# Making a quarter of the message gates in the second attention phase, and weighing 4 of 16 visits on VectorE in the first, in a graph kernel on one core

## Chip, cores and metric

The kernel runs on one core of a Trainium2 chip. The metric is the device time of one execution in microseconds, from three runs of each kernel on the same chip; lower is better.

## What is computed

A graph has 12,500 nodes with 256 features and 200,000 edges, sorted by their target, with 64 attributes each. Two graph attention layers of four heads come first, then a layer of gated messages. Cut to what matters here:

```python
def gat_conv(h, src, dst, W, al, ar, residual):
    feat = (h @ W).reshape(N, H, D)
    e = leaky_relu(el[src] + er[dst])
    ex = exp(e - segment_max(e, dst)[dst])
    a = ex / segment_sum(ex, dst)[dst]
    rst = segment_sum(feat[src] * a, dst)
    ...
gate = sigmoid(silu(rbf @ W1 + b1) @ W2 + b2)
msg = gate * h[src]
aggr = segment_sum(msg, dst)
```

The gate depends on the edge's attributes `rbf` alone, not on any node. So it can be made before the nodes are known.

## The kernel before, in words

Edges are cut into blocks of 128, nodes into tiles of 128. A **visit** is one block of edges against one tile of nodes. There are 104 turns (`NI`) of `U` = 16 visits, the same in both attention phases and in the message phase. Everything that a turn loads has two buffers, `p` = 0 and 1. The phases follow each other: set-up, nodes projected, `attend` (layer 1), nodes projected again, `attend` (layer 2), `renew_nodes`, `pass_messages`, `finish_nodes`. Each is a block in which every engine runs its own list, written out by hand; they meet at semaphores.

**`attend`, one turn i.** GpSimd gathers the rows of 16 visits of a later turn (L957), each pair of visits only once `summed` says that the buffer's old rows are used. ScalarE takes two exponentials (`weights`, L1028 and L1029) as soon as VectorE has `diff`, then multiplies each visit's rows by its four heads' weights, four copies with a scale per visit (L1039), and tells `weighed` after each visit. TensorE sums each visit by a one-hot product (`sums`, L1004) into one of four PSUM banks, and VectorE adds the bank to the accumulator (`add`, L1136; L1132 for visit 0). Between these, TensorE and VectorE prepare the weights of turn i+1 in steps (`prepare`). TensorE's steps come behind the sums of visits 5, 6, 7, 9, 11 and 15: the transposition L976 (it waits for the gathers), 16 small products L982, then L987, L990, L993 with L994, and L997. VectorE's steps come behind the additions of visits 0, 4, 5, 6, 8, 10, 12 and 14: scans at L1071, the carry at L1078, `spread` at L1093, and `diff` at L1107 behind the addition of visit 10. VectorE's four one-hots (L1054) come behind visits 1, 2, 3 and 13.

**`pass_messages`, one quad of four visits.** TensorE transposes two pairs of attribute blocks (`turn`, L1418), VectorE copies the result to SBUF (L1521), TensorE makes the first products (`first`, L1428), ScalarE four SiLUs (L1481), TensorE the second products with the bias (`second`, L1441 and L1443, once for c = 0 and once for c = 1), ScalarE a Tanh for each (L1488), VectorE the gated rows (`weigh`, L1529), TensorE the sums (L1451), VectorE the additions (L1547). The order on TensorE is written out two quads ahead:

```python
turn(q + 2, ...)
second(q + 1, 0, s + 1)
sums(q, p, s, 0)
first(q + 2)
second(q + 1, 1, s + 1)
sums(q, p, s, 1)
```

## Time and profile before

| | us |
|---|---|
| three runs | 9014.81, 9005.1, 9012.79 (median 9012.79) |
| profiled execution, its own time | 9013.89 |
| its span in the trace | 9012.2 |
| first attention phase, first to last sum | about 550 to 2830 |
| second attention phase | about 3080 to 5315 |
| message phase | 5615 to 8646 |
| finish | to 9012 |

Busy over the span: PE 6943.0 (77%), DVE 5661.9 (63%), POOL 5209.3 (58%), ACT 4835.1 (54%). These shares are means over phases with different bounds, so they are to be read phase by phase. "Idle before" and "<-" in a row tell how long the engine had nothing to do and what released it. A row marked x4 merges four instructions. One product of 32-bit numbers stands as two MATMUL records.

### The profile page before, as it was taken

The numbers are of one execution on the slowest core, as the hardware profiler recorded it, in microseconds if no ns is written. First come the engines' busy times: TensorE is split into PE (matmuls) and PEld (weight loads), VectorE is DVE, ScalarE is ACT, GpSimd is POOL, SyncE is SP. The second block draws the span as 40 slices with busy tenths as digits, with TensorE's granted clock in tenths as the row PEclk, the third lists the DMA queues.
The fourth block names the chain that finished last, engine by engine and source line by source line (L and its number), as shares of the span: only waits on it lengthen the run. The fifth ranks groups of instructions, "written<-read, shape, count | busy, mean of one in ns | idle before, by whom it ended". The sixth has DMA issues, their size and how long they took to land. (4 is left out here: it accounts for less than half of the span.)

```text
span 9012.2 us, 168073 instructions
## 1 busy us (share of the span) xinstructions
PE 6943.0 (77%) x31426; PEld 4860.8 (54%) x31427; DVE 5661.9 (63%) x16641; ACT 4835.1 (54%) x17083; POOL 5209.3 (58%) x5301
## 2 busy tenths in 40 slices
PE   0557777777776477778777740999999999999989
PEld 0434444444444344444444420777777777777778
DVE  4357777777776577777777777555555555555533
ACT  0347777777774277777777764333333333333322
POOL 1057777777774377777777742555555555555520
PEclk8766666677767767766777665999999999999999
DMA  3235555555553344444444455333333333333333
GB/s 57 94 111 146 150 146 151 147 150 147 151 146 119 108 130 129 130 128 130 130 130 127 130 149 175 89 93 92 91 90 91 94 91 92 91 90 92 94 99 111
DMA packets 752416, 1061.75 MB, mean 118 GB/s; under 512 B 451804, under 2 KB 540938, under 8 KB 750682
## 3 DMA queue, kind: packets, MB, share of 16 engines
q0 software_dynamic: 266736, 753.44, 29.9%
q1 hardware_dynamic: 485562, 307.90, 12.5%
q14 instruction: 28, 0.23, 0.0%
q8 instruction: 10, 0.16, 0.0%
q10 hardware_dynamic: 80, 0.02, 0.0%
HBM read 976.45 MB, written 137.16 MB: 124 GB/s over the span
## 5 line engine op out<-in xcount | busy, mean ns | idle before, releaser
L957 POOL DMA_INDIRECT attend_G<-table,attend_index x3392 | 3391.3, 1000 | 1167.1 <-issue 862.5
L1004 PE MATMUL attend_psP<-attend_G,attend_hot 128*128 128x260 f32 x6656 | 2824.9, 557 | 554.9 <-DVE all_acc L1136 176.4
L1039 ACT ACTIVATE attend_G<-attend_G 128x64 f32<-128x64 f32 x13312 | 3199.9, 334 | 6.8
L1398 POOL DMA_INDIRECT messages_G<-h,messages_index x1696 | 1663.5, 981 | 1390.7 <-PE messages_psP L1451 1013.7
L1004 PEld LDWEIGHTS attend_psP<-attend_G,attend_hot 128*128 128x128 f32 x6656 | 1535.1, 262 | 1166.3 <-ACT attend_G L1039 708.7
L1443 PE MATMUL messages_psG<-messages_W,messages_hidden 128*128 128x256 f32 x6672 | 1673.6, 380 | 0.0
L1136 DVE TENSOR_TENSOR all_acc<-all_acc,attend_psP 128x260 f32 x3120 | 1313.2, 421 | 191.5 <-DVE all_acc L1136 54.0
L1443 PEld LDWEIGHTS messages_psG<-messages_W,messages_hidden 128*128 128x128 f32 x6672 | 1145.0, 192 | 188.4 <-issue 0.3
L1529 DVE SCALAR_TENSOR_TENSOR messages_G<-messages_gate,messages_G 128x512 f32<-128x512 f32 x834 | 583.2, 699 | 939.4 <-ACT messages_gate L1488 939.4
L1488 ACT ACTIVATE messages_gate<-messages_psG 128x512 f32<-128x512 f32 x834 | 498.0, 597 | 1223.5 <-PE messages_psG L1443 1221.0
L1481 ACT ACTIVATE messages_hidden<-messages_psH,messages_b 128x256 f32<-128x256 f32 x1672 | 654.7, 474 | 627.4 <-PE messages_psH L1428 627.4
L1547 DVE TENSOR_TENSOR all_acc<-all_acc,messages_psP 128x256 f32 x1664 | 697.6, 419 | 296.3 <-DVE messages_G L1529 176.7
L1451 PE MATMUL messages_psP<-messages_G,messages_hot 128*128 128x256 f32 x3328 | 854.5, 380 | 0.0
L1028 ACT ACTIVATE attend_shrink<-attend_old 1x4 f32<-1x4 f32 x210 | 42.9, 204 | 1252.9 <-DVE attend_diff L1107 1252.9
L1451 PEld LDWEIGHTS messages_psP<-messages_G,messages_hot 128*128 128x128 f32 x3328 | 634.1, 191 | 84.1
L1054 DVE TENSOR_TENSOR attend_hot<-all_col,attend_local_c 128x512 f32<-128x512 f32 x840 | 576.0, 686 | 0.0
L1428 PE MATMUL messages_psH<-messages_rbfT,messages_W 64*128 64x256 f32 x3344 | 475.8, 403 | 88.9 <-DVE messages_rbfT L1521 88.9
L976 PE MATMUL attend_psA<-all_ident,attend_G 128*64 128x128 f32 x210 | 83.4, 397 | 515.9 <-DMA attend_G<-table,attend_index 513.3
L1441 PE MATMUL messages_psG<-messages_b_wide,messages_ones_wide 128*128 128x256 bf16 x1668 | 459.8, 276 | 2.4 <-ACT messages_hidden L1481 2.4
L1428 PEld LDWEIGHTS messages_psH<-messages_rbfT,messages_W 64*128 64x128 f32 x3344 | 290.8, 187 | 251.7 <-issue 213.9
L1418 PE MATMUL messages_psX<-all_ident,messages_rbf 128*128 128x128 f32 x836 | 160.3, 274 | 303.3 <-DMA messages_rbf<-attr 303.3
L976 PEld LDWEIGHTS attend_psA<-all_ident,attend_G 128*64 128x64 f32 x210 | 30.2, 144 | 616.1 <-issue 616.1
(221 smaller groups left out, 6510.9 us busy)
## 6 DMA issues: line engine op xcount, KB each, us to landing
attend_local_b<-local_row SPq DMA_DIRECT2D x212, 512.0 KB
attend_G<-table,attend_index POOLq DMA_INDIRECT x3392
messages_rbf<-attr SPq DMA_DIRECT2D x1696, 32.0 KB
attr<-in_edge_attr_dram SPq DMA_DIRECT2D x104, 480.0 KB
messages_G<-h,messages_index POOLq DMA_INDIRECT x1696
table<-project_row POOLq DMA_DIRECT2D x48, 520.0 KB, 3.5
h<-project_h POOLq DMA_DIRECT2D x24, 512.0 KB, 3.2
renew_hin<-h SPq DMA_DIRECT2D x24, 512.0 KB, 3.8
```

Source lines behind the costliest of these rows:

```text
L957: pool.indirect_dma_start(G[:, p, u, :], None, M.table, bass.IndirectOffsetOnAxis(index[:, p, u:u + 1], 0))\
L1004: pe.matmul(psP[:, u % BANKS, 0:ROW], hot[:, p, u, :], G[:, p, u, :], start=True, stop=True).then_inc(summed, 1)
L1039: ins = act.activation(row, row, ACT.Copy, scale=G[:, p, u, h * HW + D:h * HW + HW])
L1054: dve.tensor_tensor(hot[:, p, part, :], K.col[:, :].unsqueeze(1).broadcast_to([P, U // 4, P]), local_c[:, p, part].unsqueeze(2).broadcast_ ...
L1136: ins = dve.tensor_tensor(s, s, psP[:, u % BANKS, 0:ROW], ALU.add)
L1398: pool.indirect_dma_start(G[:, p, u, :], None, M.h3, bass.IndirectOffsetOnAxis(index[:, p, u:u + 1], 0))\
L1428: mm = pe.matmul(psH[:, n, m * 2 * P:(m + 1) * 2 * P], W1[rows, m * P:m * P + P], rbfT[rows, :], start=True, stop=True)
L1443: mm = pe.matmul(out, hidden[:, s % 2, m, e:e + P], W2[:, m, :], start=False, stop=(m == 1))
L1451: pe.matmul(psP[:, c, k, :], hot[:, p, s * Q + v, :], G[:, p, s * Q + v, :], start=True, stop=True).then_inc(summed, 1)
L1481: ins = act.activation(hidden[:, s, m, n * 2 * P:(n + 1) * 2 * P], psH[:, n, m * 2 * P:(m + 1) * 2 * P], ACT.Silu, bias=b1[:, m:m + 1])
L1529: dve.scalar_tensor_tensor(G[:, p, u:u + 2, :], gate[:, c, :, :], 1.0, G[:, p, u:u + 2, :], ALU.add, ALU.mult)\
L1547: dve.tensor_tensor(a, a, psP[:, c, v % 2, :], ALU.add).then_inc(added, 1)
```

## The change

In the **first attention phase** `OWN` is 12. ScalarE weighs visits 0 to 11; VectorE weighs 12 and 13 in one instruction of 128x512 behind the addition of visit 7, and 14 and 15 in another behind that of visit 9. `sums` waits for the one or the other.

In the **second attention phase** ScalarE still weighs all 16, and the gates of the first four visits of each turn are made there: SP loads four attribute blocks per turn, TensorE transposes them behind the sum of visit 0, VectorE copies behind the addition of visit 1, TensorE makes the first products behind the sum of visit 3, ScalarE the four SiLUs behind visit 6, TensorE the second products behind the sums of visits 8 and 10, ScalarE a Tanh behind visits 14 and 15, and SP stores 128 x 1024 gates to DRAM.

In the **message phase** the first quad of each turn (s = 0) has no `turn`, `first`, `second`, SiLU or Tanh; one load per turn brings its gates (`early`). ScalarE does both Tanhs ahead of the next SiLUs at a turn's last quad. In both attention phases the products L982, L993, L994 and L997 share one PSUM bank (`psE`), where they had three. The diff, cut to this:

```diff
-        psR = ps("psR", [P, 512])
-        psS = ps("psS", [P, 512])
-        top_p, old_p, keep_p = psR[:, 0:R], psR[0:1, P:P + R], psS[:, 0:2 * H]
+        top_p, old_p, keep_p = psE[:, 3 * R:4 * R], psE[0:1, 4 * R:5 * R], psE[:, 5 * R:5 * R + 2 * H]
...
+        OWN = U - U // 4 if gates is None else U
+        PAIR = 2
...
+            def attributes(i, p):
+                sp.load(blocks, block_r[:, bass.ds(i * U, QUAD)])
+                for v in range(QUAD):
+                    b = sp.snap(blocks[v], min_val=0, max_val=S.EB - 1)
+                    sp.dma_start(rbf[:, p, v, :], M.attr[bass.ds(b * P, P), :]).then_inc(rbf_up[p], 16)
...
                     tables(i + 2, p)
+                    if gates is not None:
+                        sp.wait_ge(gate_turned, i + 1)
+                        attributes(i + 2, p)
+                        sp.wait_ge(gates_up, 2 * i + 4)
+                        sp.dma_start(M.gates[bass.ds(i * P, P), :], gate[:, p, :, :].rearrange("p v f -> p (v f)"))\
+                            .then_inc(gate_stored[p], 16)
...
             def sums(i, p, u):
-                pe.wait_ge(weighed, i * U + u + 1)
+                if u < OWN:
+                    pe.wait_ge(weighed, i * OWN + u + 1)
+                else:
+                    pe.wait_ge(weighed_dve, i * ((U - OWN) // PAIR) + ((u - OWN) // PAIR + 1))
...
                         sums(i, p, u)
+                        if gates is not None:
+                            if u == 0:
+                                gate_turn(i, p, j)
+                            if u == 3:
+                                gate_first(i)
+                            if u in (8, 10):
+                                gate_second(i, (u - 8) // 2)
...
-                    for u in range(U):
+                    for u in range(OWN):
...
-                        if u == U - 1:
+                        if gates is not None:
+                            if u == 6:
+                                silus(i)
+                            if u >= OWN - 2:
+                                tanh(i, p, j, u - (OWN - 2))
+                        if u == OWN - 1:
                             weights(i + 1, 1 - p)
...
+            def weigh(i, p, u):
+                if u == OWN:
+                    dve.wait_ge(weights_up, i + 1)
+                rows = heads_of(p, u, PAIR)
+                dve.tensor_tensor(rows[:, :, 0:D], rows[:, :, 0:D], rows[:, :, D:HW].broadcast_to([P, PAIR * H, D]), ALU.mult)\
+                    .then_inc(weighed_dve, 1)
...
+            weigh_after = {7: OWN, 9: OWN + PAIR} if OWN < U else {}
...
                         add(i, p, u)
+                        if gates is not None and u == 1:
+                            gate_copy(i)
+                        if u in weigh_after:
+                            weigh(i, p, weigh_after[u])
...
                         q = j * (2 * U // Q) + (p * (U // Q) + s)
-                        ahead = p * (U // Q) + s + 2
-                        turn(q + 2, ahead // (U // Q) % 2, ahead % (U // Q), j + 1 if ahead >= 2 * (U // Q) else j)
-                        second(q + 1, 0, s + 1)
+                        n1, n2 = computed(j, p, s + 1), computed(j, p, s + 2)
+                        if n2:
+                            turn(n2.number, n2.p, n2.s, n2.j)
+                        if n1:
+                            second(n1.number, 0, n1.slot)
                         pe.wait_ge(hot_up, q + 1)
                         sums(q, p, s, 0)
-                        first(q + 2)
-                        second(q + 1, 1, s + 1)
+                        if n2:
+                            first(n2.number)
+                        if n1:
+                            second(n1.number, 1, n1.slot)
                         sums(q, p, s, 1)
...
-        attend(nc, S, K, M, er3, acc, 2)
+        attend(nc, S, K, M, er3, acc, 2, gates=(V1, b1, V2, b2))
```

`gate_turn`, `gate_first`, `gate_second`, `silus`, `tanh` and `gate_copy` hold the same instructions as `turn`, `first`, `second`, `silus`, `gates` and VectorE's `turn` of the message phase, with semaphores of their own. `computed` gives nothing for s = 0 and a running number for the other three quads.

## Rows read from the trace of the kernel before

**Rows 1.** Windows: length; PE, PEld, DVE, ACT, POOL busy (instructions); granted clock; DMA; GB/s.
```profile
750.00:2750.00 2000.00, 1503.24 (x5303) 900.82 (x5303) 1458.68 (x5212) 1469.20 (x6141) 1471.26 (x1489) 0.70 0.53 149
...
3250.00:5250.00 2000.00, 1543.42 (x5440) 930.12 (x5439) 1496.60 (x5351) 1504.82 (x6289) 1508.68 (x1529) 0.70 0.47 129
...
6000.00:8250.00 2250.00, 2198.28 (x11878) 1722.55 (x11878) 1228.98 (x2499) 863.00 (x1877) 1225.35 (x1248) 1.00 0.35 92
```

**Rows 2.** Waits in total: first attention phase (750 to 2750), second (3250 to 5250).
```profile
ACT attend_shrink L1028 <- DVE attend_diff L1107: 527.8, 93, 7.1
...
POOL attend_G L957 <- issue: 386.5, 1269, 0.3
```

**Rows 3.** Timeline, ScalarE and VectorE, one turn of the second phase: start, us, engine, work.
```profile
4032.59 0.20 ACT L1028 ACTIVATE attend_shrink<-attend_old 1x4 f32<-1x4 f32 x1 [4.54 <-DVE attend_diff L1107]
...
4039.66 0.43 DVE L1136 TENSOR_TENSOR all_acc<-all_acc,attend_psP 128x260 f32 x1
...
4042.81 0.40 DVE L1071 TENSOR_TENSOR_SCAN attend_run<-attend_apart,attend_psA 64x128 f32<-64x128 f32 x1
...
4049.07 0.43 DVE L1136 TENSOR_TENSOR all_acc<-all_acc,attend_psP 128x260 f32 x1 [0.21 <-DVE all_acc L1136]
...
4052.94 0.20 ACT L1028 ACTIVATE attend_shrink<-attend_old 1x4 f32<-1x4 f32 x1 [4.51 <-DVE attend_diff L1107]
```

**Rows 4.** The same turn on TensorE: small products L976, L987, L990, L993.
```profile
4042.07 0.30 PE L976 MATMUL attend_psA<-all_ident,attend_G 128*64 128x128 f32 x1 [1.16 <-DMA attend_G<-table,attend_index]
...
4045.96 0.27 PE L987 MATMUL attend_psA<-attend_ends,all_head_of 64*4 64x32 f32 x2
...
4048.19 0.42 PE L990 MATMUL attend_psA<-attend_around,all_rows_of 4*64 4x32 f32 x2
...
4050.96 0.34 PE L993 MATMUL attend_psR<-all_ident,attend_top 64*128 64x64 f32 x1 [0.32 <-DVE attend_top L1097]
```

**Rows 5.** Windows, second part of that turn, columns as in rows 1.
```profile
4043.00:4056.00 13.00, 12.60 (x45) 7.98 (x44) 9.71 (x40) 8.46 (x36) 9.89 (x11) 0.50 0.38 102
```

**Rows 6.** Timeline, message phase.
```profile
7006.03 1.14 PE L1428 MATMUL messages_psH<-messages_rbfT,messages_W 64*128 64x256 f32 x8 [0.45 <-DVE messages_rbfT L1521]
...
7007.10 0.28 PE L1441 MATMUL messages_psG<-messages_b_wide,messages_ones_wide 128*128 128x256 bf16 x1
...
7007.19 1.57 ACT L1481 ACTIVATE messages_hidden<-messages_psH,messages_b 128x256 f32<-128x256 f32 x4 [1.83 <-PE messages_psH L1428]
...
7009.06 1.03 PE L1451 MATMUL messages_psP<-messages_G,messages_hot 128*128 128x256 f32 x4
...
7009.92 0.38 PE L1418 MATMUL messages_psX<-all_ident,messages_rbf 128*128 128x128 f32 x2
...
7011.90 0.42 DVE L1521 COPY messages_rbfT<-messages_psX 128x256 f32<-128x256 f32 x1
...
7014.21 1.56 ACT L1481 ACTIVATE messages_hidden<-messages_psH,messages_b 128x256 f32<-128x256 f32 x4 [1.33 <-PE messages_psH L1428]
```

**Rows 7.** Start of the message phase: window (columns as in rows 1), then timeline.
```profile
5637.00:5645.00 8.00, 5.62 (x19) 3.60 (x18) 2.83 (x5) 2.85 (x5) 6.07 (x7) 0.50 0.34 98
...
5638.71 1.28 ACT L1481 ACT_TABLE_LOAD   x1 [51.07 <-PE messages_psH L1428]
...
5640.00 1.57 ACT L1481 ACTIVATE messages_hidden<-messages_psH,messages_b 128x256 f32<-128x256 f32 x4
...
5641.62 0.40 PE L1441 MATMUL messages_psG<-messages_b_wide,messages_ones_wide 128*128 128x256 bf16 x1 [2.38 <-ACT messages_hidden L1481]
...
5645.58 1.61 PE L1428 MATMUL messages_psH<-messages_rbfT,messages_W 64*128 64x256 f32 x8
```

**Rows 8.** One VectorE line (min/median/max ns); costliest groups of the page, L1039 and L1488.
```profile
L1248 DVE TENSOR_TENSOR renew_q<-all_acc,renew_den x25: 691/1226/1226, 5326.6 to 5572.6; 128x1024 f32<-128x1024 f32 x24, 128x512 f32<-128x512 f32 x1
...
L1039 ACT ACTIVATE attend_G<-attend_G 128x64 f32<-128x64 f32 x13312 | 3199.9, 334 | 6.8
...
L1488 ACT ACTIVATE messages_gate<-messages_psG 128x512 f32<-128x512 f32 x834 | 498.0, 597 | 1223.5 <-PE messages_psG L1443 1221.0
```

More of the change, by code:

```diff
@@ L23 @@
 G4 = 4
+QUAD = 4
 BIG = 1.0e30
@@ L1137, in add @@
                 ins.then_inc(added, 1)
+            if gates is not None:
+                bias = Linked(dve, bias_linked)
+                dve.wait_ge(gate_weights_up, 80)
+                split_bias(dve, bias, K, b2_3, b2, part, rest)
+                dve.memset(ones_wide[:, :], 1.0)
+                bias.run(dve.memset(b2_wide[:, :], 0.0))
+                bias.run(dve.tensor_copy(b2_wide[0:3, :], b2_3[:, :]))
             dve.memset(apart[:, :, P:P + 1], 0.0)
@@ L1488, in gates, with quad @@
                 act.activation(gate[:, c, :, :], psG[:, c, :], ACT.Tanh, scale=0.5).then_inc(gate_up, 1)
-            def quad(q, s):
-                gates(q, 0)
-                silus(q + 1, 1 - s)
-                gates(q, 1)
+            def quad(n, slot, last):
+                gates(n, 0)
+                if last:
+                    gates(n, 1)
+                silus(n + 1, 1 - slot)
+                if not last:
+                    gates(n, 1)
             act.sem_inc(gate_up, 2)
@@ L1497, in _ @@
             silus(0, 0)
-            with act.Fori(0, NI * (U // Q) // 2) as pair:
-                for s in range(2):
-                    quad(pair * 2 + s, s)
-            quad(NI * (U // Q), 0)
+            with act.Fori(0, NI // 2) as j:
+                for k in range(2 * OWN):
+                    quad(j * (2 * OWN) + k, k % 2, k % OWN == OWN - 1)
         @block.vector
```

212 lines of the change are left out of this document (160 added, 52 removed).

## The prediction

> **What bounds the kernel now.** I read the windows first. Two attention phases (about 550 to 2830 us and 3080 to 5315 us) and the message phase (5615 to 8646 us) hold nearly all of the span, each in 104 turns of 16 visits. In both attention phases TensorE, VectorE, ScalarE and GpSimd are each busy for three quarters of the time and TensorE is granted 0.70 of its clock; in the message phase TensorE is busy for 98% at 1.00 [rows 1]. GpSimd issues 16 gathers per turn, so its counts give the turns: 2000 / (1489/16) = 21.5 us in the first attention phase, 2000 / (1529/16) = 20.9 in the second, 2250 / (1248/16) = 28.85 in the message phase [rows 1].
>
> Next the waits. ScalarE waits some 5.7 us per turn of the first attention phase, every time for VectorE's `diff` [rows 2]. So it is not the bound there, although it is busy for 73%. GpSimd is busy for 1509 us and loses 387 us to issue overhead, 1.24 us per gather and about 20 us per turn, so it has little slack [rows 1, 2].
>
> Last, one turn of the second phase in order of time. It runs from one exponential E (4032.59) to the next (4052.94), 20.35 us, of which ScalarE works 15.84 and waits 4.51 [rows 3]. The path goes through TensorE and VectorE: the addition of visit 1 at E+7.1, the scans at E+10.2 [rows 3]; TensorE's small products at E+9.5 (transposition), 13.4, 15.6 and 18.4 [rows 4]; then `diff`, ready just before E+20.35. TensorE stands at half clock in nearly all of the second half of it [rows 5]. Whatever is put between these small products delays the next exponential. In the message phase TensorE's own order is the bound.
>
> **The message phase: one quad in four loses its gates.** In the old order a quad takes 7.02 us (from one group of SiLUs to the next). Its rows give first products 1.07, each second product 1.96, each pair of sums 0.86 [rows 6]; the transposition is the rest, 0.2. What goes from a turn is 0.2 + 1.07 + 3.92 = 5.2 us of TensorE. It is not all won, because the quad without second products (s = 3) has nothing to cover its neighbours. Count from its start: VectorE copies the turned attributes only from 1.98 on, as now (7009.92 to 7011.90) and is done at 2.4, so the first products run from 2.5 to 3.6; sums to 4.5, transposition 4.7. The next second product needs the SiLUs, which start 1.16 after the first products and take 1.57 [rows 6]: 5.3. Then 1.96 + 0.86 + 1.07 + 1.96 + 0.86 ends the following quad at 12.1. With a full quad (7.02) and one without transposition and first products (5.75) the turn is 24.85. The turn now is 28.85 against 28.1 for four quads; a part of that surplus is in my walk already, so I take 25.0. **Gain 3.85 x 104 = 400 us**; between 5.2 x 104 = 540 (nothing exposed) and 350 (another 0.5 us per turn). One store and one load of 512 KB per turn travel beside this; DMA engines are busy for 35% here and 47% in the second attention phase [rows 1], so I cost them at nothing there. Uncovered, they would show as a wait for `tables_up`.
>
> **The second attention phase takes that work in.**
> ScalarE: four SiLUs 1.57 [rows 7], two Tanh 0.60 each [rows 8], and and the switch of the table from Exp to SiLU and back. The trace never alternates the two, so this is 0 to 2 loads of 1.28; I take 2, as a load stands ahead of the first SiLU [rows 7]. That makes 15.84 + 1.57 + 1.20 + 2.56 = 21.2, some 0.4 for broken overlap (estimate: four or five times 0.09, the 334 ns of one copy less the 240 ns at which they follow each other, 3199.9 / 13312, of L1039) [rows 8], and a wait: after seven visits and a load it stands at E+8.4 (0.4 for the exponentials, 0.96 a visit), while VectorE can copy the turned attributes only behind the addition of visit 1, from 7.5 to 7.9, and SiLUs follow 1.16 behind the first products, at 9.2. ScalarE alone thus allows **22.3 us**.
> A table load costs what its row shows: it ends at 5639.99 and the first SiLU starts at 5640.00 [rows 7]. The Trainium skill (ScalarE: Activation LUTs, What ACT_TABLE_LOAD costs) adds a drain of about 1380 ns to each switch; by that the turn on ScalarE would be 2.8 us longer, and this trace does not show it at that place.
> TensorE: the same products at half clock are the dear case. A gate's second product takes 1.96 at full clock [rows 6] and 3.96 at half (5641.62 to 5645.58, granted 0.50) [rows 7]; first products 1.07 or about 2.1; a visit's sum 0.43 [rows 6] or 1.0 (two visits between 4045.96 and 4048.19) [rows 4].
> The path: first products start at E+8.0. With sums 4 and 5 behind them the transposition comes at 10.0 (full) or 12.1 (half), 9.5 now. From it to the third small product (L987) 3.9 now; at full clock about 2.0. The second product c=0 goes between the sums 8 and 9: L990 comes 3.1 (full) to 6.2 (half) after L987, now 2.23, and of this some 0.8 is slack, since VectorE takes the result only behind its addition of 4049.07 [rows 3, 4]. The other goes between sums 10 and 11: L993 comes 3.1 to 6.3 after L990, now 2.77. From L993 to the exponential 2.0, unchanged. All full: 10.0 + 2.0 + 3.1 + 3.1 + 2.0 = 20.2, under ScalarE's 22.3. All half: 12.1 + 3.9 + 6.2 + 6.3 + 2.0 = 30.5, no steady case, for TensorE would then be dense, and its clock stands at 1.00 in the dense message phase. Mixed (transposition at 11.4, L987 as now, the first gate half and half at 4.7, the second full): 11.4 + 3.9 + 4.7 + 3.1 + 2.0 = 25.1. Between 22.3 and 25.1 I take **23.7**, 2.8 more than 20.9: **loss 2.8 x 104 = 290 us**; ends 22.1 (+125) and 26 (+530).
> Queues: SP has four attribute loads more per turn and waits for the last Tanh before the store; behind it stand the tables two turns ahead, which cannot go before the last one-hot of the next turn anyway. GpSimd's gathers get slack. VectorE gets one copy of 0.42 [rows 6], counted in the path. The bias and the longer start of VectorE are covered by the first gathers: 0, at most 10 us.
>
> **The first attention phase.** VectorE gets two 128x512 products, 0.69 each [rows 8], ahead of `diff`, on the path. Each follows an addition behind which VectorE now waits 0.21 for its own result (4049.07) [rows 3], so about 0.45 remains of each: a path of 20.35 + 0.9 = 21.3 where the turn is now 21.5 on average, late gathers included. ScalarE's four visits less (3.85 us) only lengthen its wait. With lateness of gathers still there at times I take +0.2 per turn, **20 us**; between -60 (late gathers are fully absorbed) and +110.
>
> **Sum**, against the profiled execution's own 9013.9 us (span 9012.2; 1.1 above the median of the three runs): -400 + 290 + 20 + 5 for the starts = -85, so 8929; 8928 against the median.
>
> **The rivals.**
> (a) TensorE keeps its full clock in the second attention phase. For it: TensorE gets some 6 us more of dense work, and dense stretches are at 1.00 now. Then ScalarE bounds at 22.3: -400 + 145 + 20 = -235, **8780 us**; with nothing exposed in the message phase 8640. The Trainium skill (TensorE: Matmul & The Clock Gate, What's actually happening) says that the default state is throttled and activity releases it, which points this way.
> (b) The slower side: the gate products run at half clock, ahead of the sums 9 and 11. Place: PE between L987 and L993. Price: 2.0 each and 1 to 2 for first products and sums 4 and 5. It decides from a turn of 24.5 on, where its loss of 375 and the 25 of the other terms eat the gain. For it: that very stretch stands at 0.50 now though TensorE is 97% busy in it (12.60 of 13.00) [rows 5]. At 26 us: -400 + 530 + 20 = +150, **9165 us**.
> (c) A switch of the table costs twice its load: ScalarE's turn becomes 22.3 + 2.6 = 24.9, +415, in all **9055 us**. Against it: the SiLU right behind the load [rows 7]. The drain of the page named above would be this mechanism.
> (d) ScalarE was a bound of the first attention phase after all: 3.85 x 104 = 400 less there, 8510 us. Against it: its wait in every turn [rows 2].
>
> **How the numbers follow.** Forecast (8800 to 9000, the turn of the second phase between 22.6 and 24.5) 0.50; (a) 0.19; (b) 0.22; (c) 0.05; (d) 0.02; the rest 0.02. The range takes (a) and the lower half of (b): 8750 to 9100. A measurement tells about 0.2%, 18 us, from no change. Faster: most of the forecast, (a), (d), 0.71; within 18 us, where gain and loss meet, 0.06; slower 0.23, from (b), (c) and the forecast's upper edge.
>
> **What would show it.** In the profile after: message turns of 25 us with TensorE idle before L1428's successor in one quad of four, waiting for the copy and then for SiLUs; attention turns of 23 to 24.5 with two table loads in each, and ScalarE's wait for `diff` down from 4.5 to under 2; granted clock in the second phase between 0.7 and 0.9; first-phase turns at 21.7 with ScalarE's wait up to 9. I am wrong if the message turns stay over 26, if the small products L987 to L993 are as close as now (then only ScalarE counts), or if the first phase moves by over 1 us per turn.

## The result and the profile after

The changed kernel takes 8644.6 us (median of four runs, 8638.5 to 8659.7) against 9011.8 in the same job: ratio 0.9599 [0.9587, 0.9611], 367 us less. Predicted were 8928 us and a range of 8750 to 9100. The sign was right, the size was not, and the time lies below the range.

The windows of the profile after, one in each of the three phases. Columns: stretch, its length, busy time and instructions of PE, PEld, DVE, ACT and POOL, granted TensorE clock, DMA share, GB/s.

```profile
750.00:2750.00 2000.00, 1594.73 (x5445) 937.49 (x5444) 1588.98 (x5536) 1148.13 (x4794) 1486.30 (x1526) 0.70 0.54 153
3250.00:5250.00 2000.00, 1649.92 (x7968) 1092.94 (x7969) 1493.75 (x5225) 1912.36 (x6777) 1452.60 (x1467) 0.89 0.54 154
5750.00:8250.00 2500.00, 2325.96 (x12281) 1801.03 (x12280) 1524.20 (x3123) 834.33 (x1812) 1701.18 (x1612) 1.00 0.44 122
```

GpSimd's counts give the turns again [rows 1]: 2000 / (1526/16) = 21.0 us in the first attention phase (21.5 before), 21.8 in the second (20.9), and 2500 / (1612/16) = 24.8 in the message phase (28.8). In the second attention phase the granted clock rose from 0.70 to 0.89 and ScalarE is busy for 96%. The phases read from end to end (first to last exponential, first to last sum of messages) close the account of the profiled spans, 9012.2 and 8645.7:

| | before | after | difference | forecast |
|---|---|---|---|---|
| first attention phase | 574.9 to 2814.0 | 573.5 to 2759.2 | -53 | +20 |
| second attention phase | 3129.5 to 5310.1 | 3079.5 to 5356.8 | +97 | +290 |
| message phase | 5651.2 to 8643.4 | 5691.6 to 8272.1 | -412 | -400 |
| what lies around them | | | +2 | +5 |

So the message phase came as forecast. The second attention phase costs a third of what was forecast, and the first gains where a small loss was expected.

The message phase, one turn in order of time (start, duration, engine, line, operation, idle time before it):

```profile
7003.89 1.13 PE L1596 MATMUL messages_psH<-messages_rbfT,messages_W 64*128 64x256 f32 x8 [1.28 <-DVE messages_rbfT L1691]
...
7006.75 0.28 PE L1609 MATMUL messages_psG<-messages_b_wide,messages_ones_wide 128*128 128x256 bf16 x1 [0.45 <-ACT messages_hidden L1649]
```

The quad without second products has nothing to cover its neighbours: TensorE waits 1.28 us for VectorE's copy and 0.45 for the SiLUs. These are the two waits of the walk in the prediction, whose turn was 24.85.

The waits of the two attention phases after (engine and tile, what it waited for: total us, times, longest). First phase, 750 to 2750 us:

```profile
ACT attend_shrink L1133 <- DVE attend_diff L1237: 848.4, 95, 11.4
POOL attend_G L1022 <- issue: 408.8, 1281, 3.4
POOL attend_G L1022 <- PE attend_psP L1071: 104.6, 243, 4.7
PE attend_psA L1041 <- DMA attend_G<-table,attend_index: 89.4, 63, 3.8
```

Second phase, 3250 to 5250 us:

```profile
POOL attend_G L1022 <- issue: 344.0, 1074, 2.6
POOL attend_G L1022 <- PE attend_psP L1071: 200.0, 381, 3.5
ACT attend_hidden L1140 <- PE attend_psH L1086: 65.2, 67, 1.7
```

In the first phase ScalarE's wait for `diff` grew from 527.8 [rows 2] to 848.4 us: it has four visits less and still the path ends last. In the second that wait is gone from the list. ScalarE waits for the first products instead, 0.7 us a turn.

One turn of the second phase after, from the exponential at 4025.40 to that at 4046.89 (21.49 us). First ScalarE, then the lines of TensorE that the prediction walked through, then the granted clock:

```profile
4024.11 1.28 ACT L1133 ACT_TABLE_LOAD   x1
4025.40 0.20 ACT L1133 ACTIVATE attend_shrink<-attend_old 1x4 f32<-1x4 f32 x1
...
4032.65 1.28 ACT L1140 ACT_TABLE_LOAD   x1
4034.47 1.57 ACT L1140 ACTIVATE attend_hidden<-attend_psH,attend_b 128x256 f32<-128x256 f32 x4 [0.54 <-PE attend_psH L1086]
...
4045.59 1.28 ACT L1133 ACT_TABLE_LOAD   x1
4046.89 0.20 ACT L1133 ACTIVATE attend_shrink<-attend_old 1x4 f32<-1x4 f32 x1
```

```profile
4032.36 2.08 PE L1086 MATMUL attend_psH<-attend_rbfT,attend_V 64*128 64x256 f32 x8 [1.31 <-DVE attend_rbfT L1255]
...
4036.26 0.42 PE L1041 MATMUL attend_psA<-all_ident,attend_G 128*64 128x128 f32 x1
...
4038.68 0.22 PE L1052 MATMUL attend_psA<-attend_ends,all_head_of 64*4 64x32 f32 x2
...
4041.86 0.30 PE L1055 MATMUL attend_psA<-attend_around,all_rows_of 4*64 4x32 f32 x2
...
4045.11 0.27 PE L1058 MATMUL attend_psE<-all_ident,attend_top 64*128 64x64 f32 x1
```

```profile
4029.00:4038.00 9.00, 7.69 (x37) 4.76 (x37) 6.65 (x20) 8.45 (x30) 6.46 (x7) 0.50 0.63 179
4039.00:4047.00 8.00, 7.95 (x38) 5.69 (x38) 6.21 (x26) 7.97 (x29) 5.31 (x6) 1.00 0.43 121
```

The half clock (0.50, the level of 1.2 GHz) still falls into the turn, but into its middle, where TensorE has the first products (2.08 us instead of 1.07) and the transposition. From 4039 on, where both second products run, 1.00 is granted. Before, the second part of the turn stood at 0.50 [rows 5].

### The profile page after: what moved, and what is told of

Same layout as the page of the kernel before. It is cut to its first block and busy times, and to the rows that moved or that the text cites. A ratio compares the mean times of both kernels' runs of the same rounds, so it can differ in the third digit from the quotient of the medians.

```text
span 8645.7 us, 166798 instructions
## 1 busy us (share of the span) xinstructions
PE 6666.4 (77%) x31396; PEld 4669.2 (54%) x31397; DVE 5770.3 (67%) x16862; ACT 4679.9 (54%) x15621; POOL 5322.0 (62%) x5301
## 5 line engine op out<-in xcount | busy, mean ns | idle before, releaser
L1071 PE MATMUL attend_psP<-attend_G,attend_hot 128*128 128x260 f32 x6656 | 2622.5, 515 | 366.2 <-DVE all_acc L1278 128.9
L1164 ACT ACTIVATE attend_G<-attend_G 128x64 f32<-128x64 f32 x11648 | 2825.5, 338 | 6.8
L1071 PEld LDWEIGHTS attend_psP<-attend_G,attend_hot 128*128 128x128 f32 x6656 | 1388.7, 240 | 988.2 <-issue 277.9
L1611 PE MATMUL messages_psG<-messages_W,messages_hidden 128*128 128x256 f32 x4992 | 1252.3, 380 | 0.0
L1611 PEld LDWEIGHTS messages_psG<-messages_W,messages_hidden 128*128 128x128 f32 x4992 | 855.2, 191 | 163.8 <-issue 0.3
L1649 ACT ACTIVATE messages_hidden<-messages_psH,messages_b 128x256 f32<-128x256 f32 x1252 | 491.2, 475 | 666.4 <-PE messages_psH L1596 666.4
L1703 DVE SCALAR_TENSOR_TENSOR messages_G<-messages_gate,messages_G 128x512 f32<-128x512 f32 x624 | 431.9, 692 | 627.3 <-ACT messages_gate L1656 624.4
L1099 PE MATMUL attend_psH<-attend_V,attend_hidden 128*128 128x256 f32 x1664 | 431.9, 390 | 0.0
L1274 DVE SCALAR_TENSOR_TENSOR all_acc<-all_acc,attend_keep,attend_psP 128x65 f32 x832 | 178.5, 277 | 288.3 <-PE attend_psP L1071 288.3
L1086 PE MATMUL attend_psH<-attend_rbfT,attend_V 64*128 64x256 f32 x832 | 175.1, 559 | 235.6 <-DVE attend_rbfT L1255 202.5
```

Source lines behind the costliest of these rows:

```text
L1071: pe.matmul(psP[:, u % BANKS, 0:ROW], hot[:, p, u, :], G[:, p, u, :], start=True, stop=True).then_inc(summed, 1)
L1099: mm = pe.matmul(out, hidden[:, m, e:e + P], V2[:, m, :], start=False, stop=(m == 1))
L1164: ins = act.activation(row, row, ACT.Copy, scale=G[:, p, u, h * HW + D:h * HW + HW])
L1611: mm = pe.matmul(out, hidden[:, slot, m, e:e + P], W2[:, m, :], start=False, stop=(m == 1))
L1649: ins = act.activation(hidden[:, s, m, n * 2 * P:(n + 1) * 2 * P], psH[:, n, m * 2 * P:(m + 1) * 2 * P], ACT.Silu, bias=b1[:, m:m + 1])
```

## The experiments

Seventeen kernels besides the two of the change. "Turn" is the mean distance of exponentials, or of a turn's sums in the message phase, in the profiled execution. Ratios are against the kernel before, run in the same job; e15 and e11, and e17 and e10, ran in different jobs. "E+9" is 9 us behind the exponential that opens a turn, and means of turns are over 94 turns of a phase, five left out at either end.

| kernel | ratio [95%] | turn, first | second | messages |
|---|---|---|---|---|
| before | 1 | 21.53 | 20.96 | 28.77 |
| after | 0.9599 [0.9587, 0.9611] | 20.99 | 21.85 | 24.81 |
| e1 | 0.9932 [0.9915, 0.9948] | 20.99 | 20.93 | 28.77 |
| e2 | 0.9651 [0.9635, 0.9667] | 21.57 | 21.92 | 24.80 |
| e3 | 0.9592 [0.9576, 0.9608] | 21.00 | 21.70 | 24.80 |
| e4 | 0.9588 [0.9572, 0.9604] | 20.93 | 21.81 | 24.80 |
| e5 | 0.9999 [0.9989, 1.0008] | 21.51 | 20.97 | 28.77 |
| e6 | 0.9955 [0.9939, 0.9972] | 21.09 | 21.02 | 28.77 |
| e7 | 0.9532 [0.9516, 0.9548] | 20.92 | 21.84 | 24.18 |
| e9 | 0.9503 [0.9487, 0.9519] | 21.04 | 20.99 | 24.80 |
| e10 | 0.9521 [0.9507, 0.9536] | 20.99 | 21.73 | 24.19 |
| e11 | 0.9586 [0.9573, 0.9599] | 20.97 | 22.39 | 24.18 |
| e12 | 1.0024 [1.0014, 1.0034] | 21.74 | 20.94 | 28.77 |
| e13 | 0.9949 [0.9934, 0.9965] | 20.98 | 20.98 | 28.77 |
| e14 | 0.9568 [0.9549, 0.9587] | 20.92 | 22.50 | 24.19 |
| e15 | 0.9550 [0.9535, 0.9564] | 21.03 | 22.16 | 24.19 |
| e16 | 0.9613 [0.9598, 0.9627] | 21.84 | 21.79 | 24.19 |
| e17 | 0.9536 [0.9521, 0.9552] | 21.00 | 21.95 | 24.19 |
| e18 | 0.9680 [0.9663, 0.9696] | 20.97 | 23.11 | 24.19 |

### Why the first attention phase gained

**e1: VectorE's weighing alone, added to the kernel before.**

```diff
+        OWN = U - U // 4 if layer == 1 else U
...
-                    for u in range(U):
+                    for u in range(OWN):
...
+                        if u in weigh_after:
+                            weigh(i, p, weigh_after[u])
```

> The kernel before with one part of the change: VectorE weighs visits 12 to 15 in the first attention phase; PSUM banks, second phase and message phase as before. If the weighing itself made the first phase faster in the changed kernel (turns 21.53 to 20.99 us), the turn here is 21.0 and the time 9012 - 56 = 8956. If the shared PSUM bank or anything else of the change did it, and the weighing costs what I forecast, the turn is 21.7 and the time 9030. The other phases keep 20.96 and 28.77 either way.

The whole gain of the first phase is there, 0.54 us per turn, without any gate in the second.

**e2: the changed kernel, with ScalarE weighing every visit.**

```diff
-        OWN = U - U // 4 if gates is None else U
+        OWN = U
```

> The changed kernel with ScalarE weighing all 16 visits in both phases; PSUM bank, gates and message phase as changed. Counterpart of the first run. Weighing as the cause: first-phase turn back to 21.5, time 8645 + 56 = 8700. Shared bank as the cause: turn stays at 21.0, time 8645. Second phase 21.85 and message phase 24.8 in both cases.

The first phase goes back to 21.57. The PSUM tiles that now share a bank are in this kernel too, so they did not bring the gain.

**e5: the relief alone.** The kernel before, where visits 12 to 15 of the first phase are weighed by nobody.

> The kernel before; in the first attention phase ScalarE weighs visits 0 to 11 and nobody weighs 12 to 15, so these four sums are of unweighed rows. It has the relief of ScalarE without VectorE's products. If the relief is what shortened the turn (21.53 to 20.99), it is 21.0 or less, near GpSimd's 20.6; time 8915 to 8960. If it was the products' place in VectorE's order (they move the later additions and thereby the releases of the gathers), the relief alone does nothing: 21.5, 9012.

No change. Relieving ScalarE is worth nothing here, as the prediction said.

**e6: the products alone.** The kernel before; ScalarE weighs all visits, and VectorE makes two 128x512 products of a spare tile behind the additions of visits 7 and 9.

```diff
+                rows = spare
+                dve.tensor_tensor(rows[:, :, 0:D], rows[:, :, 0:D], rows[:, :, D:HW].broadcast_to([P, 2 * H, D]), ALU.mult)
...
+            weigh_after = {7: 12, 9: 14} if layer == 1 else {}
```

> The kernel before; ScalarE weighs all 16 visits, and VectorE makes two more 128x512 products on spare data behind the additions of visits 7 and 9 of the first phase. Relief as the cause: the products cost some 0.8 us per turn or are hidden behind late gathers, turn 21.5 to 22.4, time 9010 to 9105. Products as the cause: turn 21.0, time 8956.

Useless work ahead of `diff` makes the kernel faster, by most of what e1 gained (0.44 of 0.54 us per turn). Two more runs ask how.

**e12: the same two products behind the additions of visits 11 and 13,** after `diff` is out.

> The kernel of before with the two spare products of VectorE again, ScalarE weighing every visit, but behind the additions of visits 11 and 13, after `diff` is out, instead of behind 7 and 9. Theory A (the gain came because the products delay the last part of the path, so that gathers land before the next transposition asks for them): behind `diff` they delay nothing of the path, and the turn stays at 21.5: ratio 0.998 to 1.002. Theory B (VectorE's work as such makes the turn shorter, by when it leaves GpSimd or the memory alone): the gain stays, turn near 21.1, ratio about 0.9955. Slower (1.002 to 1.006) if the products hold up the keep factor at the end of the turn.

The gain is gone, and the kernel is 0.24% slower.

**e13: no work added; the path of the first phase starts one visit later.**

```diff
-            after = {5, 6, 7, 9, 11, 15}
+            after = {6, 7, 8, 10, 12, 15} if layer == 1 else {5, 6, 7, 9, 11, 15}
...
+            if layer == 1:
+                after = {0, 5, 6, 7, 9, 11, 13, 15}
```

> The kernel of before; in the first attention phase alone the small products of TensorE and the steps of VectorE that prepare the next exponential stand one visit later (transposition behind the sum of visit 6 instead of 5, and so on). It adds no work. Theory A (in the first phase a transposition that asks too early waits for the last gather, and that wait stops TensorE's sums, which stops GpSimd's next gathers): asking one visit later, turn falls from 21.5 to about 21.0, ratio 0.994 to 0.997, and TensorE's wait for the gathers falls from 200 us to under 100. Rival (the turn is simply the path, so that each delay lengthens it): turn 22.2 to 22.6, ratio 1.008 to 1.013.

Turn 20.98, as the forecast of theory A. TensorE's wait for the gathers, in the list of waits of the first phase (750 to 2750 us), the kernel before first, then e6, e12 and e13:

```profile
PE attend_psA L976 <- DMA attend_G<-table,attend_index: 200.3, 88, 4.0
```

```profile
PE attend_psA L981 <- DMA attend_G<-table,attend_index: 84.5, 56, 3.5
```

```profile
PE attend_psA L981 <- DMA attend_G<-table,attend_index: 122.4, 58, 3.9
```

```profile
PE attend_psA L976 <- DMA attend_G<-table,attend_index: 45.5, 31, 2.7
```

The account that fits: GpSimd's 16 gathers take about 20 us of a turn (after: 1486.3 of work and 408.8 of issue in 95.4 turns). A turn whose transposition asks for the last of them too early stops TensorE; TensorE's sums are then late, and GpSimd waits for them before its next gathers (149.2 us before, 94.5 in e6). A delay ahead of `diff` lets the gathers land first. The place of the gain agrees: on the mean the transposition stands at E+10.7 before, at E+9.5 after, at 9.6 in e6 and at 10.2 in e13. The steps behind it take 10.8 us together before and in e13, and 11.5 after and in e6.

Two things do not follow from it. In e12 the wait for the gathers fell as well, from 200.3 to 122.4 us, and nothing was gained, so this wait does not measure the gain. In e13 GpSimd's wait for the sums did not fall (154.5). There 0.2 of the 0.55 us lies in the gathers themselves: 1489 of them keep GpSimd busy for 1471.3 us in this stretch before, 0.988 us each, and in e13 it is 0.974. In e12 it is 1.001, and over 16 gathers this is the 0.2 us that its turn lost. Why a gather gets shorter or longer no run shows. The clock is not the cause: the stretch was granted 0.70 before, 0.71 in e6, 0.67 in e12 and 0.68 in e13.

### What the second attention phase costs, and why

**e3: VectorE weighs in both phases** (`OWN = U - U // 4`).

> The changed kernel with VectorE weighing 4 of 16 visits in the second phase too. If ScalarE (96% busy) is the bound of the second phase, taking 3.85 us per turn from it brings the turn from 21.85 to where GpSimd (about 20.6) or the path over VectorE stands: 21.0 to 21.3, so 60 to 90 us less, 8555 to 8585. If the gate products on the path over TensorE and VectorE set the 21.85, two more VectorE products of 0.6 each on that path make it 22.3 to 23.0: 8690 to 8765.

ScalarE's busy time in 3250 to 5250 us falls from 1912 to 1592 us, its turn only from 21.85 to 21.70. Its relief is answered by a new wait, for the second products:

```profile
ACT attend_gate L1148 <- PE attend_psH L1099: 296.1, 184, 4.0
```

**e4: no table switch.** The SiLUs are computed as Tanh, so the gates' hidden layer has other values.

```diff
-                                             ACT.Silu, bias=b1[:, m:m + 1])
+                                             ACT.Tanh, bias=b1[:, m:m + 1])
```

> The changed kernel with Tanh in place of SiLU in the second attention phase, so that no table is switched there; a quarter of the gates is then another function. The loads of 1.28 us, two per turn, fall away. If ScalarE is the bound, its turn is 21.85 - 2.6 = 19.3 and the next bound shows: GpSimd or VectorE's path, 20.7 to 21.2, so 70 to 120 us less, 8525 to 8575. If each switch costs a drain beyond the load, ScalarE's idle time falls by more than the loads. If the path over TensorE is the bound, the turn stays at 21.8 and ScalarE waits 2.6 us more for diff.

Two loads of 1.28 us less per turn, and the turn stays (21.81). ScalarE waits for `diff` again:

```profile
ACT attend_shrink L1133 <- DVE attend_diff L1237: 86.8, 92, 1.4
```

So relieving ScalarE is answered by the path over VectorE and TensorE, at nearly the same height. That ScalarE would hold the turn near 21.85 if the path alone were shorter is argued from its busy time, not shown: no run shortens the path and keeps the tables.

**e9: e4, and the gates hold the bias alone:** the eight second products L1099 of a turn are left out.

> The fourth run (Tanh for SiLU, no table switch, second phase at 21.81 although ScalarE waits 3.3 us per turn) without the 8 second products per gate pair: the hidden layer is left out and the gates hold the bias alone. If the gate products between the sums 8 to 11 are what the path holds more, L1055 and L1058 come closer by up to 1.9 us and the turn falls to GpSimd's 20.6 to 21.0: 85 to 125 us less than 8642. If the path is long because the transposition of the logits comes late behind the first products, it stays at 21.5 to 21.8. With less dense work TensorE's granted clock should fall from 0.90 toward 0.75, which takes a part of it back.

Turn 20.99. With the tables out of the way, the second products are worth 0.8 us per turn, though they occupy 4 us of TensorE. On the mean the two steps that held them, L1052 to L1055 and on to L1058, shrink by 1.6 us, and 0.8 comes back ahead of them, where the step from the transposition to L1052 grows from 2.3 to 3.1 us. What makes that step long or short is told in the part on why the prediction was wrong.

**e10: e3 and e7 together** (e7 below).

> The changed kernel with two edits seen before: VectorE weighs visits 12 to 15 in both attention phases, and the message phase copies the turned attributes of the quad without gates ahead of the additions before it. If the two lie in different phases and do not touch each other, their gains against the changed kernel add: about 2 us for the first (within what can be told) and 70 for the second, so 8570 to 8580 us, message turns of 24.2, second-phase turns of 21.7. Rival: the earlier copy moved the clock or the transfers of the phase before, then the sum is off by over 20 us.

The gains add as expected, to 8572 us.

**e11: e10, with the first products at the start of the turn.**

```diff
+                    if gates is not None:
+                        gate_turn(i, p, j)
                     for u in range(U):
                         sums(i, p, u)
...
-                            if u == 0:
-                                gate_turn(i, p, j)
-                            if u == 3:
+                            if u == 0:
                                 gate_first(i)
```

> The kernel before this one, and in the second attention phase the attributes are turned ahead of the sum of visit 0, copied by VectorE ahead of its addition of visit 0, and the first products follow the sum of visit 0 instead of that of visit 3. Theory (the path over VectorE and TensorE sets the turn, and the first products, 2.1 us at half clock at E+7, lie on it): they move into the time in which TensorE waits for the first weighed visits, and the turn falls by 0.5 to 1.5 us from 21.7, to about 20.9: 80 us less, 8490. Rival 1 (ScalarE with its two table loads is the bound): turn stays at 21.5 to 21.7, 8560. Rival 2 (VectorE waits at the start of the turn for the turned attributes, which wait for the Tanh of the turn before): the turn grows by up to 1 us, 8670.

Slower by 57 us than e10: the theory and rival 1 fail, and rival 2 has the sign. But single turns show something else than its mechanism: 54% of them are 21.1 us on average and 46% are 23.9. In the longer ones half clock is granted within the step from L1052 to L1055, which holds the first of the two second products, and that step takes 4.2 to 5.8 us instead of 3.17.

**e15: e11, with work put back into the old place,** eight products that nobody reads.

```diff
+            def filler():
+                for k in range(8):
+                    pe.matmul(psE[:, 384:512], V1[0:NR, 0:P], rbfT[0:NR, 0:P], start=True, stop=True)
...
+                            if u == 3:
+                                filler()
```

> The kernel with the first products moved to the start of the turn, which gave 8628 and turns of 21.2 and 23.5 in alternation, with eight 128-column products added on TensorE behind the sum of visit 3, whose output nobody reads: 1.05 us at full clock, 2.1 at half. They add work on the path. Theory A (the longer turns come from half clock in the second products, and the dense stretch ahead of them was what kept the clock up): the clock stays at 1.00 there, and the turn falls from 22.4 to 21.3 to 21.8, 60 to 110 us less. Theory B (the order of the path, or late gathers, made those turns long): the turn grows by 1 to 2 us, to 23.4 or more, 8730 and up.

The eight products took 2.05 us at full clock (twice my estimate), on the path, and the kernel is 23 us faster than e11 (ratios 0.9550 and 0.9586); theory B's turn of 23.4 is out. Turns at 1.00 throughout take 20.6 to 21.0 us with that work in them. The gain is smaller than theory A's 60 to 110, since a third of the turns has half clock after all, most of them in the added products themselves, and these are 24.3 us on average. The clock in the second products is not all of the gain either: the step that holds the first of them got 0.64 us shorter on the mean (3.93 to 3.29), and the step from the transposition to L1052 got 0.54 shorter (3.24 to 2.70).

**e14: e10, with the copy behind the addition of visit 0** (`u == 0` for `u == 1` at `gate_copy`).

> The kernel with both parts (VectorE weighs in both phases, early copy in the message phase), and in the second attention phase VectorE copies the turned attributes behind the addition of visit 0 instead of visit 1; the first products keep their place behind the sum of visit 3. Their start at E+7.5 to 8.1 waits for that copy, so they start some 0.7 to 1 us earlier and remain one dense stretch with sums 3 to 5. Theory (the path through the first products and the transposition sets the turn, the clock stays as it is): turn down from 21.7 to 20.9 to 21.3, 40 to 80 us less than 8572. Rival (the clock falls into the second products more often, as with the copy at the very start): turn of 22 or more, 8600 and up. Second rival (ScalarE at its two table loads is the bound): no change.

The rival came. The transposition stands earlier (at E+9.0 or 9.6 in most turns, where e10 has it at E+11.3 on the mean), the clock is lost later, in the second products, and the turn is 22.5.

**e17: e10, with TensorE's waits filled.**

```diff
+            def filler(n):
+                for k in range(n):
+                    pe.matmul(psH[:, 1, 0:P], ones_wide[:, :], b2_wide[:, 0:P], start=True, stop=True)
...
+                            filler({0: 4, 1: 4, 2: 4, 3: 24}.get(u, 0))
```

> The kernel with both parts (8572), and in the second attention phase TensorE runs products of 128 columns (bf16) that nobody reads while it waits anyway: 4 after each of the sums of visits 0 to 2, where it waits for ScalarE's next visit, and 24 after that of visit 3, where it waits up to 3 us for the copy of the turned attributes. Theory (the clock of the stretch that follows is what costs): the stretch from E+9 to E+13, at half clock in most turns now, is granted 1.00, the transposition comes at E+10.3 instead of E+11.4, and the turn falls from 21.7 to 20.7 to 21.1: 60 to 100 us less, 8470 to 8510. Rival (the clock only goes along with late gathers or another wait): no change, 8560 to 8580. Slower, 8600 and up, if the filler itself runs at half clock and stands in front of the first products.

Half of the theory came: the time did not fall (8585 against 8572; the intervals of the ratios overlap). The half clock left the stretch ahead of the transposition in nearly every turn, which then comes at E+9.6 or 10.2. The granted clock of the phase rises from 0.90 in e10 to 0.97:

```profile
3250.00:5250.00 2000.00, 1795.86 (x11200) 1292.64 (x11200) 1554.67 (x5374) 1573.34 (x5282) 1462.43 (x1458) 0.97 0.53 153
```

62% of the turns are 20.8 to 21.5 us. In the other 38% half clock falls into the second products, and they are 23.3 on average. One of each kind: the turn from 4024.39 (20.83 us) and that from 4066.70 (22.53 us), by the windows that hold the second products and their neighbours,

```profile
4037.00:4044.50 7.50, 7.50 (x39) 5.47 (x38) 6.29 (x23) 4.21 (x14) 5.67 (x7) 1.00 0.39 106
...
4080.00:4087.00 7.00, 7.00 (x28) 5.15 (x27) 5.31 (x19) 2.29 (x9) 4.89 (x6) 0.76 0.37 100
```

and by the same four matmuls of a gate's product in the timeline, at full and at half clock:

```profile
4037.98 1.03 PE L1103 MATMUL attend_psH<-attend_V,attend_hidden 128*128 128x256 f32 x4
...
4082.08 1.90 PE L1103 MATMUL attend_psH<-attend_V,attend_hidden 128*128 128x256 f32 x4
```

TensorE is busy for the whole of both windows, and one of them is granted less.

The second products are only a part of what ate the gain. On the mean the transposition comes 1.37 us earlier than in e10, the step from L1052 to L1055 is 0.56 longer, and the step from the transposition to L1052 is 1.04 longer (3.27 for 2.23), at a granted clock of 0.99. In the turn from 4024.39, the transposition and the 16 small products L1047 behind it, with the additions L1046 that compute their addresses:

```profile
4033.96 0.27 PE L1041 MATMUL attend_psA<-all_ident,attend_G 128*64 128x128 f32 x1
...
L1046 PEldq FUSED_REGOPS  x16: 53/53/59, 4034.2 to 4036.2; - x16
...
L1047 PE MATMUL attend_psE<-all_er,attend_hotT x16: 167/178/179, 4034.6 to 4036.3; 128*128 x16
```

The products come as slowly as their addresses. In the kernel after the addresses were ready ahead of time (see the part on the second attention phase below).

**e18: e14 with the same filler,** 12 products instead of 24 behind visit 3.

> The kernel whose copy stands one visit earlier (8620, turns of 20.5 to 21.1 at full clock and 22 to 24 where half clock falls into the second products), with the same filler (12 products after the sum of visit 3 instead of 24, as the wait there is shorter). The filler lies ahead of the first products and not in the stretch where the clock is lost in that kernel (E+13 to E+20). Theory (what is done ahead of a stretch decides its clock, so a filler only 8 us ahead helps little): turn between 21.5 and 22.4, 8530 to 8620. Rival (any added work keeps the clock up for the whole turn): turn 20.6 to 21.0, 8440 to 8480.

Turn 23.1, worse than the theory's 21.5 to 22.4, and far from the rival's 21. Added work does not keep the clock up for the turn; 78% of the turns are 22 us or longer, with half clock in the second products.

**e16: e10 and e13 together.**

> The kernel with both parts, and in the first attention phase the preparation of the next exponential one visit later. Theory (both edits of the first phase win the same thing, gathers that have landed when the transposition asks, and the turn of 21.0 is then GpSimd's own 16 gathers): they do not add, first phase stays at 20.9 to 21.1, 8565 to 8580. Rival (two gains): 20.5 or less, 8520. Slower, by up to 1 us per turn, if the path with VectorE's products and the later start is now longer than the gathers: 8675.

They do not add: the third, slower case. The first phase takes 21.84 us per turn, 0.85 more than with either edit alone and 0.3 more than before. The loss stands on the path: the step from L1055 to L1058 takes 4.1 us on the mean (3.1 after), and TensorE waits 1.5 us per turn in it for VectorE's `top`.

### The message phase

**e7: the changed kernel; VectorE copies the turned attributes of the quad without gates before the last additions of the quad ahead.**

```diff
-                        if n2:
+                        if n2 and s != U // Q - 1:
                             turn(n2.number)
...
+                        if s == U // Q - 2:
+                            turn(computed(j, p, s + 3).number)
                         add(q, 1, s, regs)
```

> The changed kernel; in the message phase VectorE copies the turned attributes for the quad of s = 3 ahead of the last two additions of the quad before. By my walk first products then start at 1.2 instead of 2.5 behind that quad's start and the SiLUs end at 4.0, so the message turn falls from 24.81 to 23.5: 135 us less, 8510. If the loss of cover comes from the SiLUs or from VectorE's total work rather than from this copy, the turn stays within 0.3 of 24.8: 8615 to 8645.

The turn falls by 0.63 us, half of what was expected:

```profile
7013.92 1.13 PE L1596 MATMUL messages_psH<-messages_rbfT,messages_W 64*128 64x256 f32 x8 [0.29 <-DVE messages_rbfT L1691]
...
7016.77 0.28 PE L1609 MATMUL messages_psG<-messages_b_wide,messages_ones_wide 128*128 128x256 bf16 x1 [0.44 <-ACT messages_hidden L1649]
```

Here the wait for the copy went from 1.28 to 0.29, and that for the SiLUs stayed. But the copy is waited for at another quad of the turn as well now: between 6000 and 8000 us TensorE waits for it 123 times for 44.9 us, where it was 81 times for 103.4, which is 0.7 us less per turn and not 1.0. e7 (8576 us) and e10 (8572) both beat the changed kernel, by 0.7 and 0.8%; the two cannot be told apart.

## Why the prediction was wrong

**Message phase, forecast -400, measured -412: right, with its mechanism.** 24.81 us per turn against the walk's 24.85 (its own terms add up to 24.8), with its two waits in their places. Rival (a)'s second number, 8640 for "nothing exposed", is near the result by accident: both waits are there.

**Second attention phase, forecast +290, measured +97: this is the step that failed.** The prediction chose 23.7 between ScalarE's 22.3 and a "mixed" path of 25.1. It was the path that was mis-sized:

| step of the path | before, mean | forecast | turn shown above | after, mean |
|---|---|---|---|---|
| exponential to transposition | 10.1 | 11.4 | 10.9 | 10.85 |
| to L1052 (L987 before) | 3.9 | 3.9 | 2.4 | 2.3 |
| to L1055 (L990) | 2.2 | 4.7 | 3.2 | 3.4 |
| to L1058 (L993) | 2.8 | 3.1 | 3.25 | 3.25 |
| to the exponential | 2.0 | 2.0 | 1.8 | 2.0 |
| turn | 20.95 | 25.1 | 21.5 | 21.85 |

Three of the missing 3.3 us are two terms. The prediction priced both by the half clock of [rows 5], and this was right for neither.

For the step to L1055, half and half was assumed and 1.00 was granted, in the turn shown and in 82 of 94 turns (3.2 us; 4.8 in the other 12, with half clock in a part of it). The error was to carry the granted clock of a stretch over from a profile in which TensorE had other work ahead of it.

The step to L1052 was taken "as now", and here the clock is the smaller part: in the turn shown it was granted 0.57 and still took 2.42 us for 3.89. What changed are the 16 small products in it (L982 before, L1047 after). For each of them TensorE's sequencer, the part that reads instructions ahead of the engine, first adds up an address (L981, L1046), and 16 such additions take 2.0 us. The turn of [rows 4] first, where the transposition starts at 4042.07, then the turn shown above, where it starts at 4036.26:

```profile
L981 PEldq FUSED_REGOPS  x16: 53/53/59, 4042.4 to 4044.4; - x16
...
L982 PE MATMUL attend_psE<-all_er,attend_hotT x16: 172/188/216, 4043.3 to 4044.6; 128*128 x16
```

```profile
L1046 PEldq FUSED_REGOPS  x16: 53/53/59, 4034.7 to 4036.7; - x16
...
L1047 PE MATMUL attend_psE<-all_er,attend_hotT x16: 172/173/219, 4037.3 to 4037.8; 128*128 x16
```

Before, the sequencer stood at the transposition's wait for the gathers in every turn (TensorE idle for 1.56 us on the mean), and the additions began 0.4 us behind it. After, 93 of 94 transpositions wait for nothing: TensorE still has the first products and sums to do, the sequencer has passed the wait, and in 76 turns the additions end at the first product or ahead of it, give or take 0.7 us. The clear cases of the phase: additions ahead and 1.00 granted, 1.72 us (21 turns); ahead and under 0.6, 2.5 (23); not ahead and 1.00, 3.26 (11). So the new gate work hid 1.5 us of address work that the prediction did not see in its 3.9. A faster TensorE loses this cover again (e17).

ScalarE's floor, 22.3, was too high by 0.45 against the mean turn, and some turns take 21.0. Both loads are there, at 1.28 each, and the wait for the first products as well (0.54 instead of 0.8), but its work fills 20.9 us of a turn, not 21.2 with 0.4 of broken overlap. e3 and e4 each take ScalarE's work down and leave the turn, so the floor was not the sole bound.

**Rival (a), the clock stays full, 0.19:** nearest in the phase, with a turn of 22.3 for the measured 21.85, but its number missed by 135 us: 48 there, 73 in the first phase, 12 in the messages. Nor is it what happened: not one of 94 turns kept the full clock from its exponential to L1058. **Rival (b), second products at half clock:** not this kernel's case on average, yet real. The turns in which it happens take 23.2 to 23.9 us on average in e11, e14 and e17, and the place of 1 to 2 us of other work decides how many they are. **Rival (c), dearer switches:** refuted. The exponential starts at 4025.40, 0.01 us behind the end of its load at 4025.39. The Trainium skill (ScalarE: Activation LUTs, What ACT_TABLE_LOAD costs) has a drain of about 1380 ns with each switch; this trace does not agree: in 100 turns of the phase ScalarE is idle for 0.02 us ahead of each load, and the exponential starts at most 0.07 us behind the end of its own. **Rival (d), ScalarE bounds the first phase:** refuted by e5.

**First attention phase, forecast +20, measured -53: wrong sign.** "The path gets 0.9 longer" was near for the steps behind the transposition, which got 0.66 longer, and wrong as a conclusion, for the transposition came 1.2 us earlier. The trace had the likely reason: 200.3 us of waiting for gathers at the transposition and 149.2 of GpSimd waiting for sums, in a loop, with some 1.5 us of slack per turn on GpSimd. The bound "-60" was in the text and its number came, but not its condition: 89.4 of the 200.3 us of late gathers are still there.

How firmly: that products or a delay ahead of `diff` make the first-phase gain is shown (e1, e5, e6, e12, e13); that it goes through late gathers fits the place of the gain and is in part argued. That turns of the second phase differ in length with where half clock falls is shown turn by turn in e11, e14, e15 and e17. Why it is granted here and not there was not settled: filling the waits moved it instead of removing it (e17, e18). That the address work sets the step to L1052 is read from the traces of five kernels; no run takes the additions away.

## What to carry to other kernels

A granted clock read from the old profile is not a constant of a stretch: price work for TensorE at both levels, keep both ends in the range, and look at single turns, whose lengths fall into groups. A step's length is no constant either. Ask what fills it: here it was the sequencer's address work, and that is hidden only while the engine is behind its sequencer. Where several engines wait for one another within 1 us per turn, freeing one of them buys nothing (e3, e4, e5), and moving a step later can be a gain (e13), where it waits for an engine with little slack. Before trusting such a move, run it alone and with the other one: two edits that each gain 0.5 us left the turn 0.3 us longer than with neither (e16).

## What the runs showed of the hardware

A window in which TensorE was busy for all of its 7.00 us was granted 0.76 (e17, 4080 to 4087), and one two turns earlier with the same kind of instructions 1.00. Work added to TensorE made a kernel faster (e15 against e11, 23 us), and raising the phase's mean granted clock from 0.90 to 0.97 made it none (e17 against e10, 8585 and 8572). It matters on which instructions the half clock falls, and whether the faster engine then waits for its own sequencer: 16 address additions take 2.0 us, one per 0.13 us, and the products that need them follow within 0.5 us where the additions ran ahead (after) and in 1.7 where they did not (e17). A switch of the activation table took 1.28 us and nothing more (after). Useless products on VectorE won 0.45% (e6).
